# The token feed-forward stage as a part of the mixing loop, in a fused tokenizer, attention and feed-forward kernel

## The diff under test

The three stages after the loop are gone. For each group of four batches their work is spread over the steps of the mixing loop, 13 to 24 batches behind the batch whose scores are written, and the loop runs on for 21 steps after the 64th. Its five matmul pieces (X1 to X5) share the bank `pM` with the eight projection pieces, so that four steps have thirteen pieces instead of eight, in four places of a step (a to d); ScalarE copies every piece out of the bank. VectorE's links of the new chains, and those of the old ones, stand in two places of each step, before and after `qA`. The second layer norm's gain and bias, the multiplication by the gate and the sum into `tok` are GpSimd's, and the store of a group is issued when its sum is there.

```diff
-    LAG = 7
+    LAG = 21
     SCALE = float(np.sqrt(DH))
-    LINKS = 18
+    LINKS, FL = 14, 4
+    TP = 5
+    X1, X2, X3, X4, X5 = 1, 2, 3, 4, 5
+    XL, ZL = 8, 5
     with ExitStack() as ph:
         def tmp(name, shape, dt=F32):
...
+        PIECES = {(0, "a"): KX, (0, "b"): KSX, (0, "d"): KK, (1, "a"): KQ, (1, "d"): KQ + 1, (2, "a"): KQ + 2, (2, "d"): KQ + 3, (3, "d"): KV}
+        TOKEN = {(13, "b"): X1, (14, "b"): X2, (15, "a"): X3, (21, "c"): X4, (23, "b"): X5}
...
+            def affine(h, hp):
+                pool.wait_ge(s_ty, (h + 1) * 2)
+                mark(pool, s_poolmark)
+                v = hx[hp][:, :, :].rearrange("p b (n d) -> p (b n) d", d=DH)
+                pool.tensor_tensor(v, v, fng.unsqueeze(1).broadcast_to((P, GR, DH)), ALU.mult).then_inc(s_hx, 1)
+                pool.wait_ge(s_hx, h * 2 + 1)
+                mark(pool, s_poolmark)
+                pool.tensor_tensor(v, v, fnb.unsqueeze(1).broadcast_to((P, GR, DH)), ALU.add).then_inc(s_hx, 1)
+
+            def gated(h, hp):
+                pool.wait_ge(s_tz, (h + 1) * ZL)
+                mark(pool, s_poolmark)
+                v = hx[hp][:, :, :].rearrange("p b (n d) -> p (b n) d", d=DH)
+                pool.tensor_tensor(v, v, gt[:, :, :].rearrange("p b n -> p (b n)").unsqueeze(2).broadcast_to((P, GR, DH)), ALU.mult).then_inc(s_gm, 1)
+                pool.wait_ge(s_gm, h + 1)
+                mark(pool, s_poolmark)
+                b = h * GB
+                t = tok[:, b:b + GB, :] if isinstance(b, int) else tok[:, bass.ds(b, GB), :]
+                pool.tensor_tensor(t, t, hx[hp][:, :, :], ALU.add).then_inc(s_tok, 1)
...
+                late = group_at(it, r, has, 20)
+                if late:
+                    affine(*late)
+                late = group_at(it, r, has, 8)
                 if late:
                     mixture(*late)
+                late = group_at(it, r, has, 24)
+                if late:
+                    gated(*late)
...
+            def token(h, hp, k):
+
+                if k == X1:
+                    pe.wait_ge(s_f, (h + 1) * FL)
+                if k == X3:
+                    pe.wait_ge(s_tx, h * XL + 1)
+                if k == X4:
+                    pe.wait_ge(s_hx, (h + 1) * 2)
+                mark(pe, s_pemark)
+                if k == X1:
+                    for b in range(GB):
+                        m = pe.transpose(pM[0:D, b * P:(b + 1) * P], f[hp][:, b, :], ident[:, :])
+                elif k == X2:
+                    m = pe.matmul(pM[0:D, :], fc1[:, :], fT[:, :], start=True, stop=True)
+                elif k == X3:
+                    for b in range(GB):
+                        m = pe.matmul(pM[:, b * D:(b + 1) * D], hT[:, b * P:(b + 1) * P], fc2[:, :], start=True, stop=True)
+                elif k == X4:
+                    for b in range(GB):
+                        m = pe.transpose(pM[0:D, b * P:(b + 1) * P], hx[hp][:, b, :], ident[:, :])
+                else:
+                    for b in range(GB):
+                        m = pe.matmul(pM[:, b * NH:(b + 1) * NH], hxT[:, b * P:(b + 1) * P], fgate[:, :], start=True, stop=True)
+                m.then_inc(s_tp, 1)
+
+            def through_pM(it, r, has, slot):
+
+                g, gp = it * 2 + r // GB, r // GB
+                if has(0) and piece_at(it, r, slot) is not None:
+                    ge(pe, s_tev, tokens_before(it, r, slot))
+                    piece(g + 1, piece_at(it, r, slot), 1 - gp)
+                at = token_at(it, r, has, slot)
+                if at:
+                    pe.wait_ge(s_qev, taken_before(it, r, slot))
+                    ge(pe, s_tev, tokens_before(it, r, slot))
+                    token(*at)
+
...
+                through_pM(it, r, has, "a")
                 if has(2):
...
                     m.then_inc(s_pv, 1)
-                if has(0) and piece_at(it, r, 0) is not None:
-                    piece(g + 1, piece_at(it, r, 0), 1 - gp)
+                through_pM(it, r, has, "b")
                 if has(1):
                     scores_T(it, r)
+                through_pM(it, r, has, "c")
...
                     m.then_inc(s_gl, 1)
-                if has(0) and piece_at(it, r, 1) is not None:
-                    piece(g + 1, piece_at(it, r, 1), 1 - gp)
+                through_pM(it, r, has, "d")
...
+            def through_pM(it, r, has, slot):
+
+                if has(0) and piece_at(it, r, slot) is not None:
+                    take(it * 2 + r // GB + 1, piece_at(it, r, slot), 1 - r // GB)
+                at = token_at(it, r, has, slot)
+                if at:
+                    h, hp, k = at
+                    act.wait_ge(s_tp, count_of(h, k))
+                    if k == X1:
+                        ge(act, s_tx, (h - 1) * XL + 1)
+                        act.activation(fT[:, :], pM[0:D, :], ACT.Copy).then_inc(s_tev, 1)
+                    elif k == X2:
+                        act.activation(hr[:, :], pM[0:D, :], ACT.Relu, bias=fc1b[:, 0:1]).then_inc(s_tev, 1)
+                    elif k == X3:
+                        ge(act, s_ty, (h - 1) * 2)
+                        act.activation(hid[hp][:, :, :].rearrange("p b n -> p (b n)"), pM[:, 0:GB * D], ACT.Copy).then_inc(s_tev, 1)
+                    elif k == X4:
+                        act.activation(hxT[:, :], pM[0:D, :], ACT.Copy).then_inc(s_tev, 1)
+                    else:
+                        ge(act, s_tz, (h - 1) * ZL + 2)
+                        act.activation(gr[:, :, :].rearrange("p b n -> p (b n)"), pM[:, 0:GB * NH], ACT.Copy).then_inc(s_tev, 1)
+
+                at = group_at(it, r, has, 18)
+                if at:
+                    act.wait_ge(s_tx, at[0] * XL + 7)
+                    act.activation(hsq[:, :, :], hid[at[1]][:, :, :], ACT.Square).then_inc(s_hsq, 1)
+                at = group_at(it, r, has, 24)
+                if at:
+                    act.wait_ge(s_tz, at[0] * ZL + 2)
+                    act.activation(gt[:, :, :], gt[:, :, :], ACT.Exp).then_inc(s_ge, 1)
...
+            def shown(h, hp):
+                dve.wait_ge(s_tev, count_of(h, X2))
+                chain(s_tx, h * XL + 1, dve.scalar_tensor_tensor(hT[:, :], fT[:, :], 0.0, hr[:, :], ALU.not_equal, ALU.mult))
+
+            def second(h, hp):
+                dve.wait_ge(s_tev, count_of(h, X3))
+                chain(s_tx, h * XL + 2, dve.tensor_tensor(hid[hp][:, :, :], hid[hp][:, :, :], fc2b.unsqueeze(1).broadcast_to((P, GB, D)), ALU.add))
+                chain(s_tx, h * XL + 3, dve.scalar_tensor_tensor(hid[hp][:, :, :], f[hp][:, :, :], 0.0, hid[hp][:, :, :], ALU.not_equal, ALU.mult))
+                chain(s_tx, h * XL + 4, dve.tensor_tensor(hid[hp][:, :, :], hid[hp][:, :, :], f[hp][:, :, :], ALU.add))
+
+            def hidden_mean(h, hp):
+                chain(s_tx, h * XL + 5, dve.tensor_reduce(hmean[:, :], hv[hp], AX.X, ALU.add))
+                chain(s_tx, h * XL + 6, dve.tensor_scalar(hmean[:, :], hmean[:, :], 1.0 / DH, None, ALU.mult))
+                chain(s_tx, h * XL + 7, dve.tensor_tensor(hv[hp], hv[hp], over(hmean, DH), ALU.subtract))
+
+            def hidden_spread(h, hp):
+                dve.wait_ge(s_hsq, h + 1)
+                chain(s_tx, h * XL + 8, dve.tensor_reduce(hstd[:, :], hsq[:, :, :].rearrange("p b (n d) -> p (b n) d", d=DH), AX.X, ALU.add))
+
+            def hidden_scaled(h, hp):
+                dve.wait_ge(s_hstd, h + 1)
+                ge(dve, s_tok, h - 1)
+                chain(s_ty, h * 2 + 1, dve.reciprocal(hstd[:, :], hstd[:, :]))
+                chain(s_ty, h * 2 + 2, dve.tensor_tensor(hx[hp][:, :, :].rearrange("p b (n d) -> p (b n) d", d=DH), hv[hp], over(hstd, DH), ALU.mult))
+
+            def gate_logits(h, hp):
+                dve.wait_ge(s_tev, count_of(h, X5))
+                chain(s_tz, h * ZL + 1, dve.tensor_reduce(gtop[:, :], gr[:, :, :], AX.X, ALU.max))
+                ge(dve, s_gm, h)
+                chain(s_tz, h * ZL + 2, dve.tensor_tensor(gt[:, :, :], gr[:, :, :], gtop[:, :].unsqueeze(2).broadcast_to((P, GB, NH)), ALU.subtract))
+
+            def gate_share(h, hp):
+                dve.wait_ge(s_ge, h + 1)
+                chain(s_tz, h * ZL + 3, dve.tensor_reduce(gtot[:, :], gt[:, :, :], AX.X, ALU.add))
+                chain(s_tz, h * ZL + 4, dve.reciprocal(gtot[:, :], gtot[:, :]))
+                chain(s_tz, h * ZL + 5, dve.tensor_tensor(gt[:, :, :], gt[:, :, :], gtot[:, :].unsqueeze(2).broadcast_to((P, GB, NH)), ALU.mult))
 
...
-                on(10, scaled)
-                on(6, logits)
-                on(7, gates)
-                on(9, spread_of)
+                on(8, gates)
+                on(17, hidden_mean)
+                on(10, spread_of)
+                on(18, hidden_spread)
+                on(7, logits_top)
                 if has(0):
                     dve.wait_ge(s_t, j + 1)
                     dve.tensor_tensor(qA[:, :, :], qT[gp][:, :, cols], pT[:, :, :], ALU.add).then_inc(s_qa, 1)
-                on(8, centred)
```

(129 more changed lines are left out.)

163 lines of the change are left out of this document (5 added, 158 removed).

## What the kernel has to compute

```python
hn = layernorm(mixed + resid, ln_g, ln_b)
f_n = jnp.transpose(hn, (0, 2, 1, 3)).reshape(b, s, h)
fx = f_n.reshape(b, s, nh, d)
pm = fx == 0
hx = jnp.where(pm, 0.0, fx @ fc1_w.T + fc1_b)
hx = jax.nn.relu(hx)
hx = jnp.where(pm, 0.0, hx @ fc2_w.T + fc2_b)
hx = layernorm(hx + fx, fnorm_g, fnorm_b)
fout = hx.reshape(b, s, h)
fg = jax.nn.softmax(fout @ fgate_w.T, axis=-1)
return (fout.reshape(b, s, nh, d) * fg[..., None]).reshape(b, s, h)
```

## The kernel as it stood

| What | Value |
|---|---|
| median of 3 runs | 2407.17 us (2405.49 to 2408.21) |
| the profiled execution's own time | 2407.08 us |
| its span in the profile | 2405.3 us |
| TensorE matmul (PE) busy in the span | 2152.8 us (90%) |
| VectorE (DVE) busy | 1311.9 us (55%) |
| ScalarE (ACT) busy | 925.6 us (38%) |
| GpSimd (POOL) busy | 579.3 us (24%) |
| granted TensorE clock, last three of 40 slices | 5 tenths of full speed |

### One profiled run, no edit

The page is one execution under the profiler, slowest core; times in us unless marked ns, Lnnn a source line. Parts: engine busy times, 40 slices in busy tenths (PEclk is TensorE's granted clock), DMA queues, the critical chain, the costliest instruction groups (busy, mean ns, idle before and its releaser), DMA issues. The chain is left out here.

```text
span 2405.3 us, 44958 instructions
## 1 busy us (share of the span) xinstructions
PE 2152.8 (90%) x17043; PEld 1434.4 (60%) x17043; DVE 1311.9 (55%) x2176; ACT 925.6 (38%) x1567; POOL 579.3 (24%) x1260
## 2 busy tenths in 40 slices
PE   4999999999999969998849999994999999999677
PEld 2777777777777748886625555551444444444346
DVE  4666666666666545553443333333456665666575
ACT  1333333334333323332224444442344555454222
POOL 1333433334333200002802333330011101111101
PEclk7999999999999979998659999995999999999555
DMA  2000000000000000000000000000000000000001
GB/s 73 19 10 10 9 17 9 9 9 9 17 0 0 1 25 1 0 0 1 1 0 2 1 0 0 0 2 0 1 1 1 1 0 0 0 0 1 1 0 35
DMA packets 17032, 15.96 MB, mean 7 GB/s; under 512 B 11697, under 2 KB 13681, under 8 KB 16945
## 3 DMA queue, kind: packets, MB, share of 16 engines
q1 hardware_dynamic: 16944, 14.77, 2.1%
HBM read 12.66 MB, written 2.10 MB: 6 GB/s over the span
## 5 line engine op out<-in xcount | busy, mean ns | idle before, releaser
L449 PE MATMUL pc<-cv_h,cv_ws 128*128 128x512 f32 x2112 | 556.4, 409 | 14.9 <-POOL cv_h L327 14.6
L449 PEld LDWEIGHTS pc<-cv_h,cv_ws 128*128 128x128 f32 x2112 | 385.3, 190 | 111.8 <-issue 24.0
L1653 DVE TENSOR_REDUCE mx_mx<-mx_pS 128x8 f32<-128x1024 f32 x128 | 150.8, 1221 | 158.6 <-PE mx_pS L1468 158.6
L629 DVE TENSOR_SCALAR tok<-pc,cv_bc 128x512 f32<-128x512 f32 x112 | 84.1, 751 | 221.4 <-ACT tok L520 221.4
L786 PE MATMUL ml_p<-ml_z1s,ml_w2s 128*128 128x512 f32 x768 | 179.7, 393 | 0.0
L520 ACT ACTIVATE tok<-pc,cv_bc 128x512 f32<-128x512 f32 x112 | 77.0, 687 | 235.4 <-PE pc L449 235.4
L618 DVE SCALAR_TENSOR_TENSOR cv_h<-pa,cv_h 128x512 fp32r<-128x512 f32 x256 | 162.3, 675 | 5.0 <-ACT cv_h L514 4.1
L786 PEld LDWEIGHTS ml_p<-ml_z1s,ml_w2s 128*128 128x128 f32 x768 | 144.3, 189 | 29.4
L1552 ACT ACTIVATE mx_exT<-mx_pS 128x1024 f32<-128x1024 f32 x128 | 124.1, 1021 | 96.1 <-PE mx_pS L1483 96.1
L324 POOL CAST cv_h<-cv_h 128x254 fp32r<-128x254 f32 (+1 forms) x96 | 44.7, 465 | 433.5 <-DVE cv_h L653 433.4
L514 ACT ACTIVATE cv_h<-pa 128x512 fp32r<-128x512 f32 x256 | 138.0, 597 | 23.9 <-PE pa L404 23.9
(11 more groups left out here) (275 smaller groups left out, 3957.2 us busy)
## 6 DMA issues: line engine op xcount, KB each, us to landing
cv_xw<-x SPq DMA_DIRECT2D x16, 512.0 KB, 3.3
out<-tok SPq DMA_DIRECT2D x16, 128.0 KB, 2.0
weights<-mlp_w SPq DMA_DIRECT2D x1, 1024.0 KB, 7.4
feat<-w SPq DMA_DIRECT2D x1, 512.0 KB, 5.9
feat<-w SPq DMA_DIRECT2D x2, 256.0 KB, 6.6
weights<-ffq SPq DMA_DIRECT2D x1, 320.0 KB, 3.4
weights<-mlp_w SPq DMA_DIRECT2D x1, 256.0 KB, 4.9
weights<-selg SPq DMA_DIRECT2D x1, 168.0 KB, 3.3
```

Of the source, the lines that this page charges most:

```text
L449: m = pe.matmul(pc[:, b, :], ws[:, a, first_tap[kind] + k, :], src[k][:, c], start=(at == 0), stop=(at == total - 1))
L629: dve.tensor_scalar(y[b][:, :], pc[:, b, :], bc[:, BIAS[kind]:BIAS[kind] + 1], None, ALU.add).then_inc(s_y, 1)
L1653: dve.tensor_reduce(mx[:, :, :].rearrange("p e (n c) -> p n e c", c=HP)[:, ns, :, DH], pS[:, ns, :].rearrange("p n (e t) -> p n e t", e=NE ...
```

## Expected

TensorE, nearly always occupied and tied in a ring with maximum and exponential, was taken to bound the mixing loop. 2407.2 - 172.5 + 55 + 51 = 2340.7 us, stated as 2342, between 2318 and 2368; faster by over 0.2%: 0.95.

## Measured

Change in run time: -2.6%.

The kernel takes 2343.42 us (median of 4 runs, 2339.41 to 2347.14) against 2407.24 us before (2405.49 to 2408.21): a ratio of 0.9735, with a 95% interval of 0.9718 to 0.9753, so 2.65% faster.

What follows compares the result with a forecast made beforehand.

Steps and rivals of the forecast that it cites:

- A new piece lengthens a step by nearly its own length.: Mixing loop: TensorE nearly always occupied, ring's waits already filled, so added matmul pieces cost their length, 4.5 us a group.
- the wait for the bank: Mixing loop: a step's fourth piece waits until ScalarE, busy with the exponential, empties the bank; somewhat more lost, no size.
- the other side: Loop: VectorE's added links and shared-bank waits delay every maximum; step grows over 1.9 us, kernel 2427 us; slower: 0.03.
- The count.: Mixing loop: 4.5 us for a group over about 12 full groups, counted as 55 us added.
- The removed stages.: All that stood after the loop's last result goes: 172.5 us of the 2405.3 us span, most at half the granted clock.
- The drain.: After the loop's last result: 18 us gates, mixture and norm, about 27 new chain, perhaps 6 other groups' links; 51 us.

## Looking back

### Why the prediction was right

2342 us were forecast, 2343.42 us measured.

**The cause.** Three stages of their own, 154.2 us long, gave way to 53.3 us of longer mixing loop and 38.5 us of longer drain (56.8 us from the loop's last result to the end, of which 18.3 stood there before): 154.2 - 53.3 - 38.5 = 62.4 us, against 62.7 us by the two spans and 63.8 us by the medians. The two token stages were bound by TensorE, which worked in them without a gap at half its clock; the norm between them was mostly VectorE's, and TensorE did nothing for 26.8 us there. In the stages a group of four batches cost 4.78 us in the first and 2.79 us in the last, besides 22 us for the norm over all tokens; in the loop it costs 4.2 to 4.6 us, with VectorE's, ScalarE's and GpSimd's links almost wholly behind other work, and with the same matmuls 4.48 us long instead of 7.92, since the loop's granted clock is 1.00 and the stages' was 0.50.

**"A new piece lengthens a step by nearly its own length."** Right in sum: 4.5 us of pieces were forecast, 4.48 measured, and four steps grew by 4.2 to 4.6 us. The reasoning was too simple. With the five pieces cut to a quarter of their columns or batches, 2.64 us shorter, only 1.5 us came back in four steps (the kernel took 2316.19 us); with VectorE's, GpSimd's and ScalarE's links cut to a quarter instead, 0.4 to 0.7 us came back (2333.74 us); with both, 2.3 to 2.6 (2302.46 us). So the growth is not the pieces' length alone. It is a part of that length and two delays that nearly make up for the rest: VectorE is late by up to 0.8 us with the maximum in one step of four, and TensorE waits 0.77 us until ScalarE has emptied the shared bank behind the fourth piece, X4. That the sum came so near to the pieces' length is partly luck. The prediction had named the wait for the bank, without a size, and VectorE's lateness only as the way to the other side. That this lateness has a price is shown by a kernel that leaves nothing out: with three of VectorE's links moved to where GpSimd is not at work, the maximum was on time and the loop 8.9 us shorter.

**The count.** 55 us for the loop was forecast, 53.3 measured. "About 12 full groups" was near: the steps have their full new length from the 21st batch on, which is 11 groups, and a part of it from the 13th.

**The removed stages.** 172.5 us from the last result of the loop; that is read off, not forecast. It was also said that most of it is at half clock. That this clock could not have been had back cheaply was not foreseen: with TensorE kept busy before each of the two token stages they began at full clock and lost it within 8 us, and the kernel before took 2400.35 us, 0.3% less.

**The drain.** This is the term that was mis-sized: 51 us forecast, 56.8 measured. The forecast was 18 for the last group's gates and norm, 27 for its token chain and 6 for other groups' links in the same queues. It is the 6 that was too small. Gates and norm took 24.4 us instead of 18.3, because the exponential of the gates waited 5.4 us in ScalarE's queue behind older groups' copies. The token chain then took 32.5 us, of which by the rows some 7 are again waits behind older groups' pieces and links, before X1, before X2 and behind X3; without them it would have taken about 25, an estimate from these rows, against the 27 forecast. So the older groups cost about 13 us. Shortening the pieces took 8.9 us off the drain, shortening the links 5.4, and both 16.8: it is a chain of several engines, where each new length counts.

**The errors together.** 1.7 us too much for the loop, 5.8 too little for the drain, and an allowance of 1.3 us on top of the sum: 2342 against 2343.4. Term by term it was less exact than the total looks, and profiled executions of the kernel before, with and without the added matmuls behind its loop, differ by up to 6 us already where the loop begins, so that agreement to 1.4 us is in part luck.

**The other side.** A step would have had to grow by over 1.9 us; it grew by 1.1. VectorE's added links did delay the maximum, by 0.3 us in one step and by 0.8 in another of four, and not in the other two. It did not come to 1.9, and VectorE had room left: between 1900 and 2250 us it still waited 57.3 us for TensorE before `qA` and 26.7 us before the maximum, the two places where its links stand.

### What to carry to other kernels

A tail stage that is bound by TensorE at half clock is a good candidate to be spread over a loop that holds the full clock: price it by like pieces of the loop, not by its own rows. If the loop is a ring of waits in which every wait is already filled, take the pieces' lengths as a first estimate (4.5 us here, and 4.2 to 4.6 came of it), and look next at which other engine comes late. And price the drain as one serial chain at the slow clock, with the older groups' work in the way: here that was about 13 us, twice what was allowed. Moving work one step later gained 8.9 us in the loop and gave 4.2 back in the drain.

### What the runs showed of the hardware

TensorE's granted clock fell from 1.00 to 0.50 while its matmuls followed one another without a gap in the rows: in the kernel before with TensorE kept busy ahead of the stage, it fell at 2256.1 us in a stage that had begun at 2248.4 and had no gap from 2249.8 on, and again early in the gate stage. In the kernel before as it is, the clock was 0.50 through the 65 us from 2260 to 2325, with TensorE busy for all of them. A busy share of 100% in the profile is thus no sign of a full clock. The Trainium skill, page "TensorE: Matmul & The Clock Gate", section "What's actually happening", says that the gate follows how busy the engine has been. The fall after idle time agrees with it (0.50 from 2240 to 2252 us in the kernel before, where TensorE did nothing); the fall within the stage is not explained by the busy time that the profile shows, and its cause stays open.

VectorE's operations with both inputs in SBUF became much slower beside GpSimd's: the zero mask on 128 x 256 took 0.42 us alone, 1.42 us beside GpSimd's mixture passes in the loop, and 2.04 us in the drain. The Trainium skill, page "SBUF — State Buffer", section "Who interferes with whom", says that a VectorE instruction with two inputs in SBUF contends with a GpSimd instruction that reads SBUF, and calls this an exclusive lock. The rows agree: in the drain the mask started at 2298.81 and ended at 2300.85, 0.3 us after GpSimd's pass that had begun before it (2298.49, 2.07 us long); in the loop it ended at 2017.95, again 0.3 us after the pass that had begun before it (2016.39, 1.27 us long). Cut to a quarter of its columns, the mask took 0.23 us in the loop and still 1.90 us in the drain: beside GpSimd's pass its time was not set by its own size.
